# Three copies of the sorted keys loaded one phase earlier, and one weight split moved behind two tiles

### What is the reference?

```python
q = (h @ Wq).reshape(n, H, DK); k = (h @ Wk).reshape(n, H, DK); v = (h @ Wv).reshape(n, H, DK)
e = jnp.einsum('ehd,ehd->eh', k[src], q[dst]) / np.sqrt(DK).astype(np.float32)
m = jax.ops.segment_max(e, dst, num_segments=n)
ex = jnp.exp(e - m[dst])
z = jax.ops.segment_sum(ex, dst, num_segments=n)
attn = ex / z[dst]
a = jax.ops.segment_sum(attn[:, :, None] * v[src], dst, num_segments=n).reshape(n, DM)
o = a @ Wo
```

### What was edited?

The sorted keys of layers two to four go into a buffer that outlives the softmax phase. The softmax phase issues their load behind its own three loads, and waits for it on the DMA-issuing engine before it ends; the three sums no longer load them or wait for them. In "agg1" the split of the weight matrix moves in both instruction streams from ahead of the first tile to behind the second tile's values (VectorE) and behind the second tile's carry (ScalarE); TensorE waits for the split weights only ahead of its first product. The first layer's aggregation stays as it was.

```diff
-def aggregate(nc, s, order, name, matrix, values=None, weights=None, source=None, ranked=None):
+def aggregate(nc, s, order, name, matrix, values=None, weights=None, keys=None, source=None, ranked=None):
-        key_out = f.sb("key_out", [P, SLOTS])
+        key_out = f.sb("key_out", [P, SLOTS]) if mean else keys
...
             W.load(sp)
-            sp.dma_start(key_out[:], order.key_out.partition_broadcast(P)).then_inc(setup, 16)
             if mean:
+                sp.dma_start(key_out[:], order.key_out.partition_broadcast(P)).then_inc(setup, 16)
...
-            W.split_lo(nc, dve)
-            if not mean:
+            if mean:
+                W.split_lo(nc, dve)
+            else:
                 nc.vector.memset(blank[:], 0.0).then_inc(blank_ready, 1)
...
-            dve.wait_ge(setup, 16)
+            if mean:
+                dve.wait_ge(setup, 16)
...
                 if made.exists(ET):
                     make_values(made)
+                if not mean and made.known() and made.m == 1:
+                    W.split_lo(nc, dve)
...
             if mean:
                 nc.scalar.preload_act_table(ACT.Sqrt)
-            W.split_hi(nc, act)
+                W.split_hi(nc, act)
...
+                    if not mean and carry.known() and carry.m == 1:
+                        W.split_hi(nc, act)
...
-            W.wait(pe, "w")
+            if mean:
+                W.wait(pe, "w")
...
+                    if not mean and product.known() and product.m == 0:
+                        W.wait(pe, "w")
...
# weighted_sums and weighted_rows, in each:
-        key_out = f.sb("key_out", [P, SLOTS])
+        key_out = keys
-            sp.dma_start(key_out[:], order.key_out.partition_broadcast(P)).then_inc(setup, 16)
-            dve.wait_ge(setup, 16)
...
-def softmax_weights(nc, s, order, name, scores, gain=None):
+def softmax_weights(nc, s, order, name, scores, keys, gain=None):
                 sp.dma_start(brk[0:w, c, :], order.breaks[lo:lo + w, :]).then_inc(brk_in, 16)
+            sp.dma_start(keys[:], order.key_out.partition_broadcast(P)).then_inc(keys_loaded, 16)
             sp.wait_ge(brk_in, 16 * NC)
+            sp.wait_ge(keys_loaded, 16)
...
# gnn_program, and in the same way around soft2 with agg2 and soft3 with agg3:
-            softmax_weights(nc, s, by_dst, "soft1", scores)
-            aggregate(nc, s, by_dst, "agg1", s.inputs["wo"], values=values, weights=scores)
+            with nc.sbuf_tensor("keys1", [P, SLOTS], F32) as keys:
+                softmax_weights(nc, s, by_dst, "soft1", scores, keys)
+                aggregate(nc, s, by_dst, "agg1", s.inputs["wo"], values=values, weights=scores, keys=keys)
```

More of the change, by code:

```diff
@@ L933, in _, with weighted_sums @@
             tiles(pe, ET, A + 3, step, peeled=2)
-def weighted_sums(nc, s, order, name, values, weights, small=0.0):
+def weighted_sums(nc, s, order, name, values, weights, keys, small=0.0):
     with phase(nc, name) as f:
-        key_out = f.sb("key_out", [P, SLOTS])
+        key_out = keys
         carry_keys = f.sb("carry_keys", [P, ET])
@@ L1065, in _, with weighted_rows @@
             tiles(pe, ET, 0, second_pass)
-def weighted_rows(nc, s, order, name, values, weights, table, out):
+def weighted_rows(nc, s, order, name, values, weights, keys, table, out):
     with phase(nc, name) as f:
         U = 8
-        key_out = f.sb("key_out", [P, SLOTS])
+        key_out = keys
         carry_keys = f.sb("carry_keys", [P, ET])
@@ L1477, in softmax_weights @@
         ps2 = [f.psum(f"ps2{c}", [P, 512]) for c in range(NC)]
+        keys_loaded = f.sem("keys_loaded")
         ps_ends, ps_start = f.psum("ends", [P, 512]), f.psum("start", [P, 512])
@@ L2173, in gnn_program @@
                           dots=("w_gat", "a_src_row", "a_dst_col"), gain=gain)
-            softmax_weights(nc, s, by_dst, "soft2", scores, gain=gain)
-            weighted_sums(nc, s, by_dst, "agg2", values, scores, small=1e-10)
+            with nc.sbuf_tensor("keys2", [P, SLOTS], F32) as keys:
+                softmax_weights(nc, s, by_dst, "soft2", scores, keys, gain=gain)
+                weighted_sums(nc, s, by_dst, "agg2", values, scores, keys, small=1e-10)
         node_gat(nc, s, by_dst, "res2", s.x2, s.x3, out, (s.inputs["gat_g"], s.inputs["gat_b"]))
@@ L2181, in gnn_program @@
                           {"q": (s.inputs["w3"][:, 0:D], D)}, values, scores)
-            softmax_weights(nc, s, by_src, "soft3", scores)
-            weighted_rows(nc, s, by_src, "agg3", values, scores, s.x3, out)
+            with nc.sbuf_tensor("keys3", [P, SLOTS], F32) as keys:
+                softmax_weights(nc, s, by_src, "soft3", scores, keys)
+                weighted_rows(nc, s, by_src, "agg3", values, scores, keys, s.x3, out)
 def kernel(**inputs):
```

### What does the profiler show before the change?

How to read it: one execution, slowest core, us unless ns; L and a number is a source line. 1 busy time by engine, 2 the same in 40 slices (tenths; PEclk the granted TensorE clock), 3 DMA queues, 4 the chain that set the end, 5 groups by cost and what they waited for, 6 DMA issues and landing times. The chain is left out here.

```text
span 2761.2 us, 41638 instructions
## 1 busy us (share of the span) xinstructions
PE 2262.3 (82%) x10820; PEld 1688.1 (61%) x10820; DVE 1712.2 (62%) x4489; ACT 1110.5 (40%) x2277; POOL 1221.9 (44%) x1032
## 2 busy tenths in 40 slices
PE   4309978999799996996999859978676499999775
PEld 3306756887688884774777658844222178888432
DVE  7837857999322223553799835567799833222577
ACT  0002326988322221332799823310377632222123
POOL 1754514676454452002788635400689622221146
PEclk7659988999899997998999979989899899999877
DMA  1133426886655554114699643313799831221135
GB/s 48 41 91 119 125 80 215 246 246 197 202 176 170 178 171 143 50 61 154 183 267 265 191 141 104 107 54 113 249 358 365 310 107 53 61 58 56 71 102 174
DMA packets 213515, 421.14 MB, mean 153 GB/s; under 512 B 47775, under 2 KB 49537, under 8 KB 212661
## 3 DMA queue, kind: packets, MB, share of 16 engines
q1 hardware_dynamic: 157748, 275.46, 29.6%
q0 software_dynamic: 55680, 144.72, 18.6%
HBM read 284.52 MB, written 148.49 MB: 157 GB/s over the span
## 5 line engine op out<-in xcount | busy, mean ns | idle before, releaser
L584 POOL DMA_INDIRECT qkv_xo<-x_d,other_idx x80 | 75.8, 947 | 444.7 <-PE qkv_ps_tk L573 416.6
L1364 DVE TENSOR_TENSOR qkv_prod<-qkv_ps_k,qkv_q 128x512 f32<-128x512 f32 x80 | 55.3, 691 | 313.2 <-PE qkv_ps_k L566 313.2
L1855 POOL DMA_INDIRECT ffn_x<-edge_out_d,place x80 | 125.1, 1564 | 245.3 <-DMA ffn_x<-x_d 231.8
L1404 ACT ACTIVATE values<-qkv_ps_v 128x512 f32 (+1 forms) x80 | 47.8, 597 | 392.9 <-PE qkv_ps_v L566 392.9
L584 POOL DMA_INDIRECT res_g<-edge_out_d,place x80 | 105.3, 1317 | 169.3 <-DMA res_shift<-in_gat_b 153.9
L1353 DVE TENSOR_TENSOR qkv_x_o_lo<-qkv_ps_to,qkv_x_o_hi 128x512 fp32r<-128x512 f32 x80 | 55.3, 691 | 179.5 <-ACT qkv_x_o_hi L1392 179.3
L1592 PE MATMUL res_ps_y<-res_x,packed 128*128 128x512 f32 x160 | 92.3, 660 | 81.8 <-DMA res_x<-x_d 41.2
L398 POOL DMA_INDIRECT table_d<-pay,slot x80 | 114.0, 1425 | 66.2 <-issue 66.2
L1649 POOL TENSOR_TENSOR sage_y<-sage_x,sage_half 128x512 f32<-128x512 f32 x80 | 103.7, 1297 | 86.9 <-ACT sage_z L638 66.8
L883 ACT ACTIVATE agg_hi<-agg_ps_t 128x512 fp32r<-128x512 f32 x80 | 47.9, 598 | 227.6 <-PE agg_ps_t L573 227.6
L566 PE MATMUL agg_ps_o<-agg_w_hi,agg_hi 128*128 128x512 f32 x320 | 133.3, 416 | 0.6 <-DVE agg_lo L842 0.6
(11 more groups left out here) (339 smaller groups left out, 7271.3 us busy)
## 6 DMA issues: line engine op xcount, KB each, us to landing
edge_out_d<-agg_o SPq DMA_DIRECT2D x80, 256.0 KB, 2.0
sage_x<-in_x SPq DMA_DIRECT2D x80, 256.0 KB, 3.3
x_d<-sage_z SPq DMA_DIRECT2D x80, 256.0 KB
qkv_nodes<-x_d SPq DMA_DIRECT2D x80, 256.0 KB, 3.2
xb_d<-qkv_nodes SPq DMA_DIRECT2D x80, 256.0 KB, 2.7
ffn_x<-x_d SPq DMA_DIRECT2D x80, 256.0 KB, 4.7
ffn_xb<-xb_d SPq DMA_DIRECT2D x80, 256.0 KB, 3.7
x_d<-ffn_z SPq DMA_DIRECT2D x80, 256.0 KB, 4.3
```

The lines of the kernel that those rows point to most:

```text
L584: nc.gpsimd.indirect_dma_start(out=out, out_offset=None, in_=table, in_offset=bass.IndirectOffsetOnAxis(ap=idx[:, t.m:t.m + 1], axis=0)).t ...
L1364: nc.vector.tensor_tensor(prod[:, b, :], ps_k[:], q[:, b, :], ALU.mult).then_inc(k_read, 1)
L1404: nc.scalar.activation(values[:, bass.ts(t.m, D)], ps_v[:], ACT.Copy).then_inc(v_read, 1)
L1855: nc.gpsimd.indirect_dma_start(out=x[:, r, :], out_offset=None, in_=s.edge_out, in_offset=bass.IndirectOffsetOnAxis(ap=order.place[:, t.m: ...
```

### How fast was the old version?

| what | value |
|---|---|
| median of 3 runs | 2757.35 us (2755.85 to 2763.14) |
| the profiled execution's own time | 2762.96 us |
| its span in the trace | 2761.2 us |
| mean granted TensorE clock | 0.907 |
| TensorE matmul busy | 2262.3 us (82%) |
| VectorE busy | 1712.2 us (62%) |
| ScalarE busy | 1110.5 us (40%) |
| granted clock, 1089 to 1102 us / 1116 to 1120 us / 1120 to 1124 us | 0.50 / 0.91 / 1.00 |
| TensorE busy in the stretch 1112 to 1273 us | 161.0 of 161.0 us |
| key load of the second weighted sum ("agg2") issued at | 1839.4 us |
| key load of the third ("agg3") issued at / its first mask made at | 2594.7 us / 2636.3 us |

### Faster or slower?

The edit hardly moved the run time (-0.31%).

The changed kernel takes 2750.72 us (median of 9 runs, 2746.27 to 2752.63), the kernel before in the same comparison 2760.55 us (9 runs, 2755.44 to 2763.14). The ratio is 0.9969, with a 95% interval of 0.9959 to 0.9979: 8.6 us faster by the ratio, 5.8 to 11.3 us by its interval, and 9.8 us by the medians. The profiled execution has a span of 2750.4 us (before 2761.2 us).

A forecast was written before the change was run, and what follows sets the result against it. The prediction took the start of "agg1", where VectorE waits for the keys, as the bound. 11.5 us less 3.2 us for the split gives 8.3 us; with half a microsecond taken off, 2749.6 us, range 2745 to 2756.

The forecast's parts named there:

- what the start gains reaches the end: From the first values of "agg1", tiles run as a pipeline keeping TensorE busy to the phase's end, so the gain should last.
- The removed wait: Start of "agg1": with the keys in place, the first values start near 1090.2 us instead of 1101.71 us, 11.5 us earlier.
- The price of the moved split: In "agg1", four ScalarE pieces and one VectorE piece put 3.2 us between the second tile's carry and the first reciprocal.
- The load in its new place: Softmax phase: the key load, issued at 1076.5 us, lands by 1087.3 us and fits with a margin of 1 us.
- The half microsecond taken off: Taken off the gain for a softmax phase end held a little and a TensorE clock that may rise later.
- the prediction's strongest rival: The load slows the breaks and holds all three softmax phases by 4 us each, ending at about 2761 us; no separate chance.
- The later sums: Second and third weighted sums gain nothing: the second's first mask comes 42 us after its load's issue, the third likewise.

### Why was the prediction right, and where a term was mis-sized?

**The main cause.** Before the change VectorE could make the first values of the second aggregation only when a 2,560 KB copy of the sorted keys had landed, 12.63 us after the phase's first issue. With the copy loaded in the softmax phase the first values start 11.5 us earlier, and 9.85 us of this arrive at the first transposition on TensorE; the next phase's first load of its rows still has 9.8 us of it. That what the start gains reaches the end, as TensorE stays busy in between, was right: in the changed kernel it was busy for 162.0 of 162.0 us between 1104 and 1266 us. By the timed runs the kernel is 8.6 us faster (ratio 0.9969, 0.9959 to 0.9979).

**The removed wait.** The prediction took 11.5 us for it, from the end of the key wait and two short fills. The traces show 11.51 us. This step was right.

**The price of the moved split** is the term that was mis-sized. The prediction charged 3.2 us for it: four ScalarE pieces and one VectorE piece between the second tile's carry and the first reciprocal. At the reciprocal it cost 11.51 - 8.75 = 2.8 us, as the four pieces ran in 2.17 us when all weights were there. At the first transposition it cost only 11.51 - 9.85 = 1.7 us. Before the change that transposition stood behind the sum of tile 1 on TensorE, 2.1 us after the reciprocal; after it that sum ran while the weights were split, and the transposition followed the reciprocal by 1.0 us. So a part of the split's time fell into time that TensorE needed anyway, and TensorE stood idle for 1.59 us ahead of the transposition. The prediction followed the gain to the reciprocal on VectorE and not to TensorE, and its sum of 8.3 us was 1.5 us short for that.

**What the two halves of the change do.** With the keys loaded early and the split left ahead of the first tile, the first transposition came 5.2 us earlier than before; the split and the wait for its weights then filled a large part of the gap. With the split moved and the keys loaded late, it came 2.1 us later than before. Both together bring 9.85 us. The split had been hidden behind the key load; once that load was gone it had to be hidden behind something else. In the timed runs the early keys alone gave a ratio of 0.9980 (0.9971 to 0.9989) and the moved split alone 1.0002 (0.9993 to 1.0011). What the move adds to the early keys is 4.6 us at the first transposition, and 3.7 us are left at the next phase's first load of its rows (193.1 us against 189.4 us). In the timed runs it is 1.9 us by the medians against the changed kernel, and 3.4 us against the kernel with the early keys and the moved split in the second aggregation alone, which was timed together with it. That the move pays is shown; its size in the timed runs is not known better than that.

**The load in its new place.** The prediction let it land by 1 us ahead of the softmax phase's end, from a key load that had 1 MB of weights ahead of it. There it came 10.8 us after its issue, here 9.1 us; it landed 2.4 us ahead of the phase's last operation's end, and the phase was not held. The half microsecond taken off for a held phase and a later clock was not needed. With a second load of the same size in the phase, each of the three phases was held by about 4 us, 11.8 us in all in the trace. So 4 us each, the hold that the prediction's strongest rival named, is what twice the bytes do; but not by its mechanism, a load that slows the breaks. The scans over the breaks kept their 1.22 us even then, and the phase was held because its end waited for the load.

**The later sums.** The prediction gave them nothing, because their keys were first used 42 us after the issue of their load. With the two later loads put back in their old places the kernel took 2749.23 us, against 2750.72 us with all three moved.

**Range and chances.** 2749.6 us was predicted and 2750.72 us measured, inside 2745 to 2756 us. That the two are only 1.1 us apart is in part luck. The prediction took 7.8 us off a median of 3 runs, 2757.35 us; with 9 runs the kernel before has a median of 2760.55 us, 3.2 us more, and the gain by the medians was 9.8 us, 2.0 us more. The two differences cancel in part. The forecast leaned by 0.53 to 0.42 to a difference within 0.3%; the ratio is just past that bound, and its interval covers both sides.

The granted clock rose some microseconds into the pipeline, before and after. Windows of the kernel before (stretch, length, busy times and counts of PE, PEld, DVE, ACT and POOL, then PEclk, DMA share and GB/s) show it rising from 0.50 of full speed (1.2 GHz) between 1116.21 and 1118.21 us, 7.9 to 9.9 us after the first transposition, with TensorE busy throughout:

```profile
1114.21:1116.21 2.00, 2.00 (x7) 1.52 (x6) 1.09 (x3) 0.74 (x3) 0.00 (x0) 0.50 0.00 0
1116.21:1118.21 2.00, 2.00 (x8) 1.48 (x7) 1.27 (x4) 0.00 (x0) 0.00 (x0) 0.87 0.00 0
```

The windows of the changed kernel show the same, 7.0 to 9.0 us after its first transposition at 1100.57 us. By the means of the windows (0.87 and 0.61, an estimate) the rise came 8.4 us after the first transposition before and 8.6 us after it here, so at about the same place in the pipeline:

```profile
1107.59:1109.59 2.00, 2.00 (x7) 1.61 (x6) 1.97 (x6) 0.00 (x0) 0.00 (x0) 0.61 0.00 0
1109.59:1111.59 2.00, 2.00 (x13) 1.39 (x11) 0.20 (x2) 0.00 (x0) 0.00 (x0) 1.00 0.00 0
```

That place differs between executions, each profiled once. In the two other kernels whose phase starts as the changed one's (one with the early keys for this phase alone, one with two key loads in each softmax phase), the rise came 7.1 and 7.3 us after the first transposition, and the next phase's first load of its rows at 188.7 and 188.8 us instead of 189.4 us. With the early keys and the split left ahead of the first tile it came after 6.5 us, which fits the 3.7 us that were left of 4.6 us there: in both cases about half of the shift shows in the time, 0.7 of 1.5 us and 1.0 of 2.1 us, with TensorE at 0.50 of full speed until the rise.

### What carries over to other kernels?

A load that an engine waits for at the start of a phase can move into the phase ahead if that one leaves the DMA queues idle for longer than the load takes; compare the landing time with the end of that phase's own chain. Here one load landed 2.4 us ahead of that end, and twice the load held the phase by 3.8 us. Before the wait is taken away, look at what was hidden behind it: here a weight split that cost nothing under the wait took back 4.6 of 9.85 us at the first transposition when it was left where it stood. Follow such a gain to the first operation of the engine that bounds the phase, and not to the last operation ahead of the moved work, since work in between may overlap.

### What did the runs show of the hardware?

Two loads of 2,560 KB in a row took 15.1 us to land where one took 9.1 us: the second added 6.0 us. The windows of the changed kernel's softmax phase (columns as above) show what the queues moved while the key load ran; a window counts a packet where it starts, and a DMA share above 1 tells that it counts some bytes too many:

```profile
1083.00:1085.00 2.00, 0.65 (x2) 0.10 (x2) 1.19 (x8) 0.00 (x0) 0.00 (x0) 0.50 1.09 430
...
1087.00:1089.00 2.00, 0.27 (x1) 0.18 (x1) 2.00 (x8) 0.00 (x0) 0.00 (x0) 0.50 0.00 0
```

In the kernel with two loads the same view has a stretch of 4 us at 440 GB/s:

```profile
1082.00:1086.00 4.00, 1.54 (x5) 0.97 (x5) 3.25 (x13) 0.00 (x1) 0.00 (x0) 0.50 1.03 440
```

The Trainium skill's page "DMA: Bandwidth & Descriptors", in its section "Specifications", gives 435 GB/s as the ceiling of the fabric into SBUF. The traces agree as far as these windows tell: where the share passes 1 they give 430 GB/s (share 1.09) and 440 GB/s (share 1.03), and the longer stretch from 1082 to 1089 us of the kernel with two loads gives 433 GB/s (share 1.01).

No packet of the key load starts after 1087 us in the changed kernel, but the trace has the last one end at 1087.7 us, and the wait for the load ended at 1088.0 us, so the landing was told 0.3 us behind the last moved byte here.
